# DMA transposes in place of TensorE transposes in an expert stage, and residual loads moved to another queue

**Profile.** How to read it: one execution, slowest core, us unless ns; L and a number is a source line. 1 busy time by engine, 2 the same in 40 slices (tenths; PEclk the granted TensorE clock), 3 DMA queues, 4 the chain that set the end, 5 groups by cost and what they waited for, 6 DMA issues and landing times. The chain is left out here.

```text
span 2168.8 us, 41948 instructions
## 1 busy us (share of the span) xinstructions
PE 1756.5 (81%) x12055; PEld 1110.0 (51%) x12055; DVE 1355.9 (63%) x2850; ACT 1122.2 (52%) x1954; POOL 866.2 (40%) x1107
## 2 busy tenths in 40 slices
PE   2678888898998998898898897105999999999950
PEld 1333344444444444444444443105999989999940
DVE  5577878888888888888788883253333333333328
ACT  1155466565655656655565664034555555555535
POOL 3001111324323332442432234613666666666648
PEclk9588799999989989989998996557999999999975
DMA  5446535455445454635545441057444444444438
GB/s 166 119 114 190 177 104 157 105 143 157 106 128 140 122 138 113 167 95 141 157 108 148 108 110 50 21 190 232 65 65 66 67 63 67 63 68 63 67 71 271
DMA packets 170786, 254.97 MB, mean 118 GB/s; under 512 B 44832, under 2 KB 108448, under 8 KB 170528
## 3 DMA queue, kind: packets, MB, share of 16 engines
q1 hardware_dynamic: 108208, 144.41, 25.8%
q0 software_dynamic: 45424, 87.85, 18.6%
q10 hardware_dynamic: 17024, 20.97, 3.0%
HBM read 138.98 MB, written 114.16 MB: 117 GB/s over the span
## 5 line engine op out<-in xcount | busy, mean ns | idle before, releaser
L774 ACT ACTIVATE a_probs<-stp 128x512 f32<-128x512 f32 x1024 | 573.4, 598 | 510.1 <-PE stp L682 504.9
L954 DVE TENSOR_REDUCE a_mx<-sm 128x1 f32<-128x512 f32 x1024 | 680.1, 682 | 212.1 <-PE sm L674 209.6
L674 PE MATMUL sm<-k_st,q_st 48*128 48x512 f32 x1024 | 472.0, 514 | 117.7 <-DVE a_mx L954 81.4
L682 PE MATMUL stp<-q_st,k_st 50*128 50x512 f32 x1024 | 461.4, 514 | 26.4 <-DMA q_st<-mt_d 23.9
L674 PEld LDWEIGHTS sm<-k_st,q_st 48*128 48x128 f32 x1024 | 188.4, 204 | 487.6 <-DVE a_mx L954 302.2
L1361 DVE SCALAR_TENSOR_TENSOR e_h<-ps_u,u_scale,e_sg 128x512 f32<-128x512 f32 x144 | 108.1, 751 | 332.1 <-PE ps_u L1272 332.1
L652 PE MATMUL cacc<-a_probs,v_aug 128*32 128x512 f32 x2048 | 310.8, 682 | 1.3 <-ACT a_probs L774 1.2
L1234 POOL DMA_INDIRECT sum_d<-e_yw,e_pair x144 | 230.3, 1599 | 200.2 <-ACT e_yw L1337 168.8
L682 PEld LDWEIGHTS stp<-q_st,k_st 50*128 50x128 f32 x1024 | 184.0, 202 | 44.4 <-issue 19.9
L1223 POOL DMA_INDIRECT e_xg<-xn_d,e_pair x144 | 142.1, 987 | 97.0 <-DMA e_pair<-table_d 53.4
L465 POOL TENSOR_SCALAR a_rs<-a_st 128x4 f32<-128x4 f32 x48 | 11.0, 229 | 425.3 <-DVE a_st L791 425.3
(11 more groups left out here) (210 smaller groups left out, 3155.0 us busy)
## 6 DMA issues: line engine op xcount, KB each, us to landing
qk_d<-a_qk_hi SPq DMA_DIRECT2D x256, 128.0 KB, 2.4
q_st<-qk_d SPq DMA_DIRECT2D x128, 192.0 KB, 3.5
k_st<-qk_d SPq DMA_DIRECT2D x128, 192.0 KB, 4.3
qk_d<-a_qk_lo SPq DMA_DIRECT2D x128, 128.0 KB, 3.9
y_d<-a_y POOLq DMA_DIRECT2D x16, 512.0 KB, 4.8
a_xp<-in_L_attn_hidden_states POOLq DMA_DIRECT2D x16, 512.0 KB, 7.9
a_yp<-y_d POOLq DMA_DIRECT2D x16, 512.0 KB, 8.9
sum_d<-zeros SPq DMA_DIRECT2D x16, 512.0 KB, 3.9
```

The source lines that it names most:

```text
L674: te.matmul(sm[r % 2][:], q_st[at:at + KR, ga, slot, t * P:(t + 1) * P], k_st[at:at + KR, ga, slot, :], start=True, stop=True).then_inc(sm ...
L682: te.matmul(stp[r % 2][:], k_st[at:at + KM, g, r // 2, j * P:(j + 1) * P], q_st[at:at + KM, g, r // 2, :], start=True, stop=True).then_inc ...
L774: sc.activation(probs[:, j % 2, r, :], stp[r % 2][:], ACT.Exp, scale=HD ** -0.5).then_inc(exp_done, 1)
L954: ve.reduce_max(mx[:, ga % 2, row:row + 1], sm[r % 2][:], AX_X).then_inc(max_done[r % 2], 1)
```

**Timings so far.**

| what | value |
|---|---|
| time, median of 3 | 2176.2 us (2174.18 to 2189.04) |
| the profiled execution's own time, its span | 2170.3 us, 2168.8 us |
| TensorE busy in the span | 1756.5 us (81%) |
| ScalarE busy in the span | 1122.2 us (52%) |
| GpSimd busy in the span | 866.2 us (40%) |
| mean granted clock of TensorE in the span | 0.877 |

**Computes.**

```python
x = x + _layernorm(_L0_attn_ref(_layernorm(x), gamma, beta, W_qkv, b_qkv, W_out, b_out))
x = x + _layernorm(_L0_ffn_ref(_layernorm(x), router, w_gate, w_up, w_down))

def _L0_ffn_ref(x, router_kernel_DE, kernel_gating_EDF, kernel_up_EDF, kernel_down_EFD):
    ...
    weights_BSK, indices_BSK = jax.lax.top_k(probs_BSE, TOP_K)          # 2 of 8
    norm_weights_BSK = jax.nn.softmax(weights_BSK, axis=-1)
    ...
    gating_BSEF = jnp.einsum('BSD,EDF->BSEF', x, kernel_gating_EDF)     # D 256, F 512
    act_BSEF = jax.nn.silu(gating_BSEF)
    up_BSEF = jnp.einsum('BSD,EDF->BSEF', x, kernel_up_EDF)
    fuse_BSEF = act_BSEF * up_BSEF
    down_BSED = jnp.einsum('BSEF,EFD->BSED', fuse_BSEF, kernel_down_EFD)
    return jnp.einsum('BSED,BSE->BSD', down_BSED, full_weights_BSE)
```

**Patch.** The rows are transposed by DMA from `xg` straight to `x_t`: two instructions per tile, each 128 rows by 512 values, issued by SyncE. TensorE's eight transposes, ScalarE's copy and the PSUM buffers `ps_x` are gone, `x_t` has four buffers and not two, SyncE's loads of `pair` run four tiles ahead of the transposes, and the gather's wait for a free `xg` is on the DMA transpose. The 16 residual loads are issued by ScalarE, one in each of tiles 8 to 23.

```diff
 SUB = 2
+XT = 4
+PAIRS_AHEAD = 4
 TE = SUB * P
...
-        x_t = sb("x_t", [P, 2, 4 * N], F16)
+        x_t = sb("x_t", [P, XT, 4 * N], F16)
...
-        ident16 = sb("ident16", [P, P], F16)
-        ps_x = [ctx.enter_context(nc.psum_tensor(f"ps_x{i}", [P, 4 * N], F16)) for i in range(2)]
...
-        xt_full, xt_free = sem("xt_full"), sem("xt_free")
+        xt_in = [sem(f"xt_in{k}") for k in range(XT)]
...
             @block.sync
             def _(sp):
-                def body(i, k, o):
+                def pairs(i, k, o):
                     off = sp.value_load(R["tile_off"][0:1, bass.ds(i, 1)], min_val=0, max_val=E * RT - TE)
                     wait(sp, stored[k % 4], 16 * SUB * (2 * o + k // 4 - 1))
                     sp.dma_start(pair[:, k], table_d[bass.ds(off, TE), :].rearrange("(s p) c -> p s c", p=P)).then_inc(pair_in[k], 16)
-                def rows_ahead():
-                    for n in range(ahead(T)):
-                        sp.dma_start(R["x2_ahead"][:, n], x2_d[n * 512:(n + 1) * 512, :].rearrange("(t p) h -> p t h", p=P)).then_inc(R["x2_ahead_in"], 16)
-                steps(sp, body, rows_ahead)
+                def x_turn(i, k, o):
+                    sp.wait_ge(x_in[k % 4], 16 * SUB * (o * (U // 4) + k // 4 + 1))
+                    wait(sp, u_full, 2 * (i - XT + 1))
+                    for s in range(SUB):
+                        turned = x_t[:, k % XT, :].rearrange("p (c n) -> p c n", c=4)[:, :, s * P:(s + 1) * P]
+                        sp.dma_start_transpose(turned, xg[:, k % 4, s, :]).then_inc(xt_in[k % XT], 16)
+                def body(i, k, o):
+                    if there(i, PAIRS_AHEAD):
+                        pairs(i + PAIRS_AHEAD, (k + PAIRS_AHEAD) % U, o + (k + PAIRS_AHEAD) // U)
+                    x_turn(i, k, o)
+                for k in range(PAIRS_AHEAD):
+                    pairs(k, k, 0)
+                steps(sp, body)
             @block.gpsimd
             def _(pool):
                 def gather(i, k, o):
                     pool.wait_ge(pair_in[k], 16 * (o + 1))
-                    wait(pool, xt_full, i - 3)
+                    if there(i, -4):
+                        pool.wait_ge(xt_in[k % XT], 16 * SUB * (2 * o + k // 4))
...
-                def x_turn(i, k, o):
-                    pe.wait_ge(x_in[k % 4], 16 * SUB * (o * (U // 4) + k // 4 + 1))
-                    wait(pe, xt_free, i - 1)
-                    for s in range(SUB):
-                        for c in range(4):
-                            last = te.transpose(ps_x[k % 2][:, c * N + s * P:c * N + (s + 1) * P], xg[:, k % 4, s, c * P:(c + 1) * P], ident16[:])
-                    last.then_inc(xt_full, 1)
...
-                            x_hi, x_lo = (x_t[:, k % 2, (2 * a + c) * N:(2 * a + c + 1) * N] for a in range(2))
+                            x_hi, x_lo = (x_t[:, k % XT, (2 * a + c) * N:(2 * a + c + 1) * N] for a in range(2))
...
                     for k in range(U):
-                        pe.wait_ge(xt_free, i + k + 1)
+                        pe.wait_ge(xt_in[k % XT], 16 * SUB * (o * (U // XT) + k // XT + 1))
                         project(i + k, k, e, 0, 0, ps_g, g_full, sg_done)
                         project(i + k, k, e, 1, 0, ps_u, u_full, h_done)
-                        if there(i, k + 1):
-                            x_turn(i + k + 1, (k + 1) % U, o + (k + 1) // U)
                         project(i + k, k, e, 0, 1, ps_g, g_full, sg_done)
                         project(i + k, k, e, 1, 1, ps_u, u_full, h_done)
...
-                def x_copy(i, k):
-                    act.wait_ge(xt_full, i + 1)
-                    wait(act, u_full, 2 * (i - 1))
-                    sc.activation(x_t[:, k % 2, :], ps_x[k % 2][:], ACT.Copy).then_inc(xt_free, 1)
...
+                def row_ahead(n):
+                    act.dma_start(R["x2_ahead"][:, n], x2_d[n * 512:(n + 1) * 512, :].rearrange("(t p) h -> p t h", p=P)).then_inc(R["x2_ahead_in"], 16)
                 def body(i, k, o):
+                    if U <= i < U + ahead(T):
+                        row_ahead(i - U)
                     silu(i, k, 0)
-                    if there(i, 1):
-                        x_copy(i + 1, (k + 1) % 2)
                     silu(i, k, 1)
                     high(i, k)
                     if there(i, -1):
```

More of the change, by code:

```diff
@@ L1173, in experts @@
         x_in, stored = [sem(f"x_in{k}") for k in range(4)], [sem(f"stored{k}") for k in range(4)]
-        xt_full, xt_free = sem("xt_full"), sem("xt_free")
+        xt_in = [sem(f"xt_in{k}") for k in range(XT)]
         g_full, u_full, sg_done, h_done = sem("g_full"), sem("u_full"), sem("sg_done"), sem("h_done")
-        passed, ident_done = sem("passed"), sem("ident_done")
+        passed = sem("passed")
         h_hi, h_lo = sem("h_hi"), sem("h_lo")
@@ L1305, in body @@
                         last_e, e = e, next_e
-                pe.wait_ge(ident_done, 1)
-                x_turn(0, 0, 0)
                 body(0, 0)
@@ L1347, in body @@
                         weighted(i - 1, (k - 1) % U, o if k >= 1 else o - 1)
-                x_copy(0, 0)
                 steps(act, body)
@@ L1354, in _ @@
                 ve = nc.vector
-                ve.tensor_copy(ident16[:], R["ident"][:]).then_inc(ident_done, 1)
                 def hidden(i, k, half):
```

**Effect.** The edit saved 1.1% of the run time.

The changed kernel takes 2154.5 us (median of 11 runs, 2145.22 to 2166.21), against 2182.84 us for the kernel before in the same runs. The ratio on record is 0.9885, with a 95% interval of 0.9863 to 0.9907: faster by 1.15%, about 25 us.

The account below looks back on a forecast made before the run. The prediction took TensorE, busy for all of a 100 us window at full clock, to bound the expert stage. It summed 2176 - 31 + 2 = 2147 us and predicted 2148 us, range 2138 to 2300 us.

Parts of the forecast that it names:

- 31 us saved on TensorE: Expert stage: taking the eight transposes, about 0.43 us per tile, off TensorE saves 31 us over 72 tiles.
- About 2 us lost at the first tile: First tile: a DMA round trip replaces 0.4 us of transposes and a copy, charged at an estimated 2 us.
- The transposes keep up: Expert stage: DMA transposes were expected not to set the pace, giving 2148 us; faster by over 1% had chance 0.52.
- The slow case: SyncE's queue: two 5 us transposes in turn make a tile 10 us, adding 123 us; slower by over 1%, chance 0.35.
- Several microseconds of latency are hidden: Expert stage: four x_t buffers and gathers three tiles ahead hide several microseconds; a gather lands in 2.8 us.
- 4.6 us of DMA time per tile are spare: DMA engines, busy for 0.42 of the window, have about 4.6 us per tile to spare at the new pace.
- Moving the residual loads gives about nothing: Residual loads: moving them behind ScalarE was claimed to give about nothing.

**Why the prediction was right, and where it was off.**

The main cause is TensorE's own time. In the expert stage TensorE is full, and eight transposes per tile cost it 0.45 us of 8.29 us. With them gone a tile takes 7.84 us, and the stage from first product to last scatter is 29.5 us shorter (608.25 to 578.71). With eight transposes per tile put back on TensorE, feeding nothing, and the DMA transposes kept, the kernel took 2183.37 us against 2182.16 before (ratio 1.0005, 0.9975 to 1.0035), at 8.29 us per tile. ScalarE's lost copy, the hand-over between engines and the deeper buffers give nothing that can be measured.

- *31 us saved on TensorE (72 tiles x 0.43 us).* Right in mechanism and nearly in size: the stage is 29.5 us shorter, with 2.0 us lost to waits for transposed rows. The pace after, 7.84 us, is close to the 7.86 us that was worked out from the starts of neighbouring products.
- *About 2 us lost at the first tile.* Measured 2.48 us: the first product comes 8.97 us after the first gather's issue, against 6.49. The 2 us were a guess that no row priced, so the near hit is partly luck: from the first tile's transposes to its first product it is 4.86 us by DMA (1488.35 to 1493.21), where TensorE's transposes and the copy took 2.21 (1483.87 to 1486.08).
- *The transposes keep up, so the forecast is 2148 us, 1.3% faster.* Right in the outcome: the ratio 0.9885 is 1.15% faster, and the forecast ratio, 2148 / 2176.2 = 0.987, lies in its interval. The slow case, about 2300 us, needed each of a tile's two transposes to take 5 us in SyncE's queue; each holds it for 1.25 us, and TensorE waits only 2.0 us for transposed rows after the first tile. The working had no price for the transposes and counted their lead in tiles, not in time, so that they fit is in part luck, as the next step shows.
- *Several microseconds of latency are hidden, since gathers run three tiles ahead and x_t has four buffers; 4.6 us of DMA time per tile are spare.* This step was mis-sized. (The 4.6 us took 0.42 of the new, shorter tile; 0.42 of 8.29 us is 3.5 us, which leaves 4.4 us.) Three tiles ahead in the program is much less in time, because a gather stands behind the scatter in front of it, and the scatter waits for a finished product. In the timeline of the changed kernel this is to be seen:

```profile
1663.32 2.52 SPq L1214 DMA_TRANSPOSE e_x_t<-e_xg  x2
...
1668.28 0.28 PE L1272 MATMUL ps_g<-e_x_t,we_hi 128*128 128x256 f16 x1 [1.30 <-DMA e_x_t<-e_xg]
...
1839.06 1.01 POOL L1233 DMA_INDIRECT e_xg<-xn_d,e_pair  x1 [0.30 <-issue]
1840.37 0.97 POOL L1233 DMA_INDIRECT e_xg<-xn_d,e_pair  x1 [0.31 <-issue]
...
1841.61 0.27 PE L1272 MATMUL ps_g<-e_x_t,we_hi 128*128 128x256 f16 x1
...
1843.11 2.66 SPq L1214 DMA_TRANSPOSE e_x_t<-e_xg  x2
...
1849.47 0.27 PE L1272 MATMUL ps_g<-e_x_t,we_hi 128*128 128x256 f16 x1
```

  The gather from 1839.06 on and the transposes at 1843.11 are for the tile that TensorE starts at 1849.47: the gather leads by 10.4 us, 1.3 tiles. The transposes are issued 1.5 us after TensorE began the tile before. They leave the queue at 1845.77. At the first tile it took another 2.2 us (1490.98 to 1493.21) until TensorE could start, and at the wait shown above 2.4 us (1665.84 to 1668.28). An estimate from these: the rows are there at about 1848.0 to 1848.2, some 1.3 to 1.5 us before they are wanted. So the change fits, but closely. With every transpose issued twice into spare buffers (and two of the 16 residual loads left out to make room), some 1.5 us more of packet time per tile and far inside the 4.4 us, TensorE waited before 44 tiles after the first and the kernel took 2241.31 us (ratio 1.03). With the gathers issued one tile earlier as well it took 2206.47 us (ratio 1.009), and the stage won back 39 of the 85 us that doubling had added. For these 39 us the limit is the lead of the gathers; for the other 46 it is open.
- *Moving the residual loads gives about nothing.* True alone: in the kernel before it made a ratio of 1.0002. It is not true beside the DMA transposes. With the 16 loads put back on SyncE after the eighth tile and the transposes by DMA, the loads held the queue for 26.17 us, TensorE stopped once for 23.37 us, and the stage took 608.1 us, as long as before. The second part of the change earns nothing by itself, and in that kernel (one run) the first earned nothing without it.

Open: the 46 us that doubled transposes still cost with earlier gathers were not split between SyncE's order (the transposes stand behind a load of row numbers, which waits for an old scatter: 50.3 us of waits in 300 us) and the transfers slowing each other.

**What to carry to other kernels.**

Where TensorE is full at full clock, an instruction taken off it is worth about its share of the pace, times its count, and this can be read from the trace before the change (here 31 us read, 29.5 measured). What moves to a DMA queue needs lead, not only bandwidth: count it from the time at which the transfer is issued in the trace to the time at which its data are wanted, not from the number of buffers or the tiles by which the program runs ahead. Before a transfer that is wanted soon is put into a queue, look for large loads in the same queue: here they cost 29.4 us of the stage where they stayed.

**What the runs showed of the hardware.**

A DMA transpose of 128 rows by 512 fp16 values, SBUF to SBUF, holds the issuing queue for 1.25 us. TensorE could start on a tile's rows 2.2 us after the queue was free at the first tile and 2.4 us after it at a later wait; in the kernel with doubled transposes it was 3.4 us (1852.27 to 1855.68). A tile's 256 KB take 1.53 us of packet time on all 16 engines, 171 GB/s of that time; five residual loads that ScalarE issued, 2.62 MB, took 2.4% of 360 us, 303 GB/s. Packet times overlap: while the 16 loads ran in SyncE's queue the DMA share was 1.10 to 1.15, so a share below 1 does not say how much is free. The Trainium skill, on its page "Advanced Engine Details and Errata", section "X-Bar Transpose (TRN2)", says that transposing transfers are as fast as regular ones, at an expected 350 to 400 GB/s; here they took nearly twice the packet time of the plain loads per byte, so the measurement decides. The loads also move in larger packets (2.62 MB in 2640, where SyncE's queue has 12.04 MB in 61408), so what transposing alone costs is not separated.

A transpose of a 128x128 block on TensorE costs 0.45 us / 8 = 56 ns of its pace in this stream. The Trainium skill, on "VectorE: DVE Perf Modes", section "The three transpose paths", lists 390 ns for TensorE and 1309 ns for the DMA crossbar for a 128x128 block in bf16; an estimate from the second figure would be 8 x 1309 ns = 10.5 us per tile. The trace does not agree: the eight blocks of a tile hold the queue for 2.5 us, and at the first tile TensorE started 4.86 us after their issue (1488.35 to 1493.21).
